# First attention: pairs of q and k exchanged by a permutation product instead of a second projection

### What is the reference?

```python
q = (x @ wq).reshape(b, s, N_HEADS, HEAD_DIM)      # 16 heads of 16
k = (x @ wk).reshape(b, s, N_HEADS, HEAD_DIM)
q = apply_rope(q, cos, sin)      # even, odd -> even*cos - odd*sin, even*sin + odd*cos
k = apply_rope(k, cos, sin)
mask = (j <= i) & (i - j <= WINDOW_PER_SIDE)       # 128
scores = where(mask, einsum('bqhd,bkhd->bhqk', q, k) * scale, min)
out = einsum('bhqk,bkhd->bqhd', softmax(scores), v).reshape(b, s, -1) @ wo
```

### What was edited?

The weights with exchanged columns are gone. After a group has been projected (J), VectorE splits it as it is into two fp32r parts in a new buffer `swapped` and multiplies it by the cosines. A new unit X multiplies both parts on TensorE by a 128x128 permutation matrix that exchanges neighbouring partitions, adding them up in bank 7; VectorE then multiplies the product by the signed sines, adds and splits as before. The list of units changes too: the windowed attention took up to three projection units after each S unit, from the fifth S on for T and J; now it takes one (two for the pairs J1 J and V1 V) from the second S on.

```diff
@@ -204,13 +204,12 @@
 
 
 
-    NJ = 8 if windowed else 4
     rounds = 4 if windowed else 8
     per_group = rounds // 4
     units = 8 if windowed else 16
-    weight = {"Z": 0, "S": 4 if windowed else 2, "O": 5, "O1": 5, "H": 2, "T": 2, "J1": 4, "J": 4, "V1": 4, "V": 4}
+    weight = {"Z": 0, "S": 4 if windowed else 2, "O": 5, "O1": 5, "H": 2, "T": 2, "J1": 4, "J": 4, "X": 2, "V1": 4, "V": 4}
     project = [(k, n, 1) for n in range(2) for k in ("V1", "V")] + [("T", 0, 2), ("T", 1, 2)] \
-        + [(k, j, 2) for j in range(NJ) for k in ("J1", "J")]
+        + [(k, j, 2) for j in range(4) for k in ("J1", "J", "X")[:3 if windowed else 2]]
     others = [("Z", 0, 2)]
     for r in range(rounds):
         for s in range(4):
...
@@ -220,9 +219,10 @@
                 others.append(("H", (r - 1) // per_group - 1, 0))
             others.append(("S", 4 * r + s, 0))
 
-            for _ in range(3 if windowed else 1):
-                if project and 4 * r + s >= (4 if windowed and project[0][2] == 2 else 1):
+            if project and 4 * r + s >= 1:
+                if windowed and project[0][0] in ("V1", "J1"):
                     others.append(project.pop(0))
+                others.append(project.pop(0))
         if r:
             others.append(("O", r - 1, 0))
     others += [("O1", rounds - 1, 0)] + ([("H", 2, 0)] if windowed else []) + [("O", rounds - 1, 0), ("H", 3, 0)]
...
@@ -279,9 +278,9 @@
         ahead_of_all += [then.pop(0)] + maxima[:SPREAD]
         maxima = maxima[SPREAD:]
     ahead_of_all += maxima
-    BANK7 = "TJVH"
+    BANK7 = "TJXVH"
     x_units = lambda plan: sum(k in BANK7 for k, _, _ in plan)
-    LINKS = {"J": 1, "H": 1}
+    LINKS = {"J": 1, "X": 2, "H": 1}
     links = lambda plan: sum(LINKS.get(k, 0) + 2 * (k == "M" and n % UPT == UPT - 1) for k, n, _ in plan)
 
     def first(it, c):
...
@@ -327,6 +326,8 @@
         if windowed:
             rope = sb("rope", [P, 2, SEQ])
             gain = sb("gain", [P, 2, D])
+            swap_in, swap, swapped = sb("swap_in", [P, P]), sb("swap", [P, P], F32R), sb("swapped", [P, 2, SEQ], F32R)
+            loads += [(swap_in[:], w["swap"], weights_in)]
             loads += [(rope[:], w["rope"], weights_in), (gain[:], w["gain"], weights_in),
                       (rows[:, 0:2, :], w["window"], weights_in)]
         pending = row_statistics_and(loads)
...
@@ -506,6 +507,7 @@
             def _(dve):
                 if windowed:
                     dve.wait_ge(weights_in, 16 * NW)
+                    dve.tensor_copy(swap[:], swap_in[:])
                     dve.tensor_copy(window_bf[:], rows[:, 0:2, :]).then_inc(window_ready, 1)
 
                     dve.wait_ge(window_ready, 1)
...
@@ -530,33 +532,37 @@
                                                     ALU.subtract, ALU.mult)
                         ins.then_inc(z_normed, 1)
                     elif kind == "J":
-                        g = n // 2 if windowed else n
-
                         dve.wait_ge(x_done, x + 1)
-                        if windowed and n % 2 == 0:
-                            dve.tensor_tensor(rows[:, 0, :], psum[:, 7, :], rope[:, 0, :], ALU.mult
-                                              ).then_inc(x_free, 1)
+                        if windowed:
+                            link(dve.tensor_copy(swapped[:, 0, :], psum[:, 7, :]))
+                            dve.tensor_tensor(rows[:, 0, :], psum[:, 7, :], rope[:, 0, :], ALU.mult)
+                            dve.tensor_tensor(swapped[:, 1, :], psum[:, 7, :], swapped[:, 0, :].bitcast(F32),
+                                              ALU.subtract).then_inc(x_free, 1)
+                            dve.wait_ge(x_free, x + 1)
                             return
-                        if windowed:
-                            dve.tensor_tensor(rows[:, 1, :], psum[:, 7, :], rope[:, 1, :], ALU.mult
-                                              ).then_inc(x_free, 1)
+
+                        def done(ins):
+                            ins.then_inc(x_free, 1)
                             dve.wait_ge(x_free, x + 1)
-                            link(dve.tensor_tensor(rows[:, 0, :], rows[:, 0, :], rows[:, 1, :], ALU.add))
-
-                            def done(ins):
-                                ins.then_inc(parts_ready, 1)
-                                dve.wait_ge(parts_ready, b * NPJ + g + 1)
-                            whole = rows[:, 0, :]
-                        else:
-                            def done(ins):
-                                ins.then_inc(x_free, 1)
-                                dve.wait_ge(x_free, x + 1)
-                                dve.sem_inc(parts_ready, 1)
-                            whole = psum[:, 7, :]
+                            dve.sem_inc(parts_ready, 1)
 
                         if not first(it, c):
-                            dve.wait_ge(parts_out[g], b * 16)
-                        split(whole, g, b, done)
+                            dve.wait_ge(parts_out[n], b * 16)
+                        split(psum[:, 7, :], n, b, done)
+                    elif kind == "X":
+
+                        dve.wait_ge(x_done, x + 1)
+                        dve.tensor_tensor(rows[:, 1, :], psum[:, 7, :], rope[:, 1, :], ALU.mult).then_inc(x_free, 1)
+                        dve.wait_ge(x_free, x + 1)
+                        link(dve.tensor_tensor(rows[:, 0, :], rows[:, 0, :], rows[:, 1, :], ALU.add))
+
+                        def done(ins):
+                            ins.then_inc(parts_ready, 1)
+                            dve.wait_ge(parts_ready, b * NPJ + n + 1)
+
+                        if not first(it, c):
+                            dve.wait_ge(parts_out[n], b * 16)
+                        split(rows[:, 0, :], n, b, done)
                     elif kind == "M":
                         i = n // UPT
                         k = n + max(i - 1, 0) + (1 if i and n % UPT > UPT // 2 else 0)
...
@@ -637,8 +643,7 @@
                         ins.then_inc(x_done, 1)
                     elif kind in ("J1", "J"):
 
-                        g, swapped = (n // 2, n % 2) if windowed else (n, 0)
-                        col = (g // KD * (2 if windowed else 1) + swapped) * D + (g % KD) * P
+                        col = n * P
                         k = KD - 1
                         if kind == "J1":
                             bank7_free(x)
...
@@ -646,6 +651,11 @@
                         ins = pe.matmul(bank7, wqk[:, k, col:col + P], zT[:, k, :], start=(k == 0), stop=(k == KD - 1))
                         if kind == "J":
                             ins.then_inc(x_done, 1)
+                    elif kind == "X":
+                        bank7_free(x)
+                        for part in range(2):
+                            ins = pe.matmul(bank7, swap[:], swapped[:, part, :], start=(part == 0), stop=(part == 1))
+                        ins.then_inc(x_done, 1)
                     elif kind in ("V1", "V"):
                         i = 1
                         if kind == "V1":
...
@@ -1864,20 +1874,19 @@
     before = (np.arange(P)[:, None] < np.arange(P)[None, :]).astype(np.float32)
     count = np.concatenate([before, np.ones((P, P)), np.tile(np.arange(NE), (P, 1))], 1)
     return {"rope": rope.astype(np.float32), "window": window.astype(np.float32), "count": count.astype(np.float32),
-            "ident": np.eye(P, dtype=np.float32)}
+            "ident": np.eye(P, dtype=np.float32), "swap": np.eye(P, dtype=np.float32)[np.arange(P) ^ 1]}
 
 
 def layouts(i):
 
     i = {k.replace("L0_", ""): np.asarray(v) for k, v in i.items()}
-    swap = np.arange(D) ^ 1
     both = lambda g, b: np.ascontiguousarray(np.broadcast_to(np.stack([g, b])[None], (P, 2, D)))
     fc1 = i["ffn_fc1_w"].transpose(0, 2, 1).reshape(NE, KD, P, EH).transpose(0, 2, 1, 3)
     fc2 = i["ffn_fc2_w"].reshape(NE, KE, P, D).transpose(0, 2, 1, 3)
     wq, wk = i["attn_a_wq"], i["attn_a_wk"]
     return {
         "x": i["attn_a_x"].reshape(NTOK, D),
-        "a_qk": by_rows(np.concatenate([wq, wq[:, swap], wk, wk[:, swap]], 1), KD),
+        "a_qk": by_rows(np.concatenate([wq, wk], 1), KD),
         "a_v": by_rows(i["attn_a_wv"], KD), "a_o": by_rows(i["attn_a_wo"], KD),
         "ln1": both(i["attn_a_ln1_g"], i["attn_a_ln1_b"]), "ln2": both(i["attn_a_ln2_g"], i["attn_a_ln2_b"]),
         "w1": by_rows(padded(i["attn_a_w1"], (D, HIDP)), KD), "w3": by_rows(padded(i["attn_a_w3"], (D, HIDP)), KD),
```

More of the change, by code:

```diff
@@ L367, in attention @@
         chain = pr.sem("chain")
-        NW = 6 if windowed else 3
+        NW = 7 if windowed else 3
         LOADS = 16 * 2 * NPROD * 2
@@ L1809, in build @@
         attention(pr, "a_", True, y_res, stats2, stats["stat"],
-                  {"qk": a["a_qk"], "v": a["a_v"], "o": a["a_o"], "rope": a["rope"], "gain": a["ln1"],
+                  {"qk": a["a_qk"], "v": a["a_v"], "o": a["a_o"], "rope": a["rope"], "gain": a["ln1"], "swap": a["swap"],
```

### What did one profiled run look like?

One profiled execution on the slowest core, in us unless ns is written; L12 is line 12 of the kernel. 1 busy time (PEld: TensorE's weight loads), 2 busy tenths in 40 slices (PEclk: granted clock), 3 DMA queues, 4 the chain that ended last, 5 costly groups with the idle time before them and its releaser, 6 DMA issues. The chain is left out here.

```text
span 2852.9 us, 35859 instructions
## 1 busy us (share of the span) xinstructions
PE 2320.9 (81%) x11872; PEld 1478.0 (52%) x11872; DVE 1528.1 (54%) x3206; ACT 937.9 (33%) x1256; POOL 665.0 (23%) x602
## 2 busy tenths in 40 slices
PE   0788999989878884799995478888889933599997
PEld 0234444445557673688884133333333333488886
DVE  7444555545355554455553567777676434455553
ACT  0012222223421110355552014454444711355543
POOL 2011000110024332344552200000000026354543
PEclk9879999999988997899997659999997965799999
DMA  4534442243032101234324533332332051243422
GB/s 133 96 60 69 76 73 53 50 61 66 2 135 45 45 27 28 79 74 104 69 27 92 103 50 75 76 69 57 75 67 31 2 150 30 58 104 69 104 30 27
DMA packets 132644, 188.31 MB, mean 66 GB/s; under 512 B 36846, under 2 KB 82318, under 8 KB 128272
## 3 DMA queue, kind: packets, MB, share of 16 engines
q1 hardware_dynamic: 101776, 156.45, 24.2%
q0 software_dynamic: 30720, 29.99, 7.1%
HBM read 120.50 MB, written 69.60 MB: 67 GB/s over the span
## 5 line engine op out<-in xcount | busy, mean ns | idle before, releaser
L571 DVE TENSOR_REDUCE b_row_max<-banks 128x1 f32<-128x512 f32 x512 | 334.6, 687 | 123.9 <-PE banks L683 110.5
L492 ACT ACTIVATE b_probs<-banks 128x1024 f32<-128x1024 f32 x256 | 254.4, 1025 | 297.3 <-PE banks L719 296.0
L568 DVE TENSOR_REDUCE a_row_max<-banks 128x2 f32<-128x512 f32 (+1 forms) x256 | 157.6, 623 | 236.9 <-PE banks L677 232.7
L492 ACT ACTIVATE a_probs<-banks 128x1024 f32<-128x1024 f32 x128 | 130.1, 1024 | 360.7 <-PE banks L712 360.6
L683 PE MATMUL banks<-b_k_stack,b_q_stack 48*128 48x512 f32 x512 | 224.7, 543 | 26.8 <-DVE b_row_max L571 26.5
L683 PEld LDWEIGHTS banks<-b_k_stack,b_q_stack 48*128 48x128 f32 x512 | 86.7, 201 | 248.7 <-DVE b_row_max L571 220.8
L1299 PE MATMUL banks<-n_rowsT,n_fc_parts 128*128 128x512 f32 x768 | 182.8, 394 | 2.1 <-DVE n_rowsT L1199 2.1
L1299 PE MATMUL banks<-m_rowsT,m_fc_parts 128*128 128x512 f32 x768 | 182.3, 393 | 2.1 <-DVE m_rowsT L1199 2.1
L646 PE MATMUL banks<-a_zT,a_wqk 128*128 128x512 f32 x256 | 152.9, 692 | 31.7 <-DVE a_rows L537 20.3
L1314 PE MATMUL banks<-n_hid_parts,n_fc_parts 128*128 128x512 f32 x768 | 178.3, 391 | 0.0
L1314 PE MATMUL banks<-m_hid_parts,m_fc_parts 128*128 128x512 f32 x768 | 178.2, 391 | 0.0
(11 more groups left out here) (234 smaller groups left out, 4003.0 us busy)
## 6 DMA issues: line engine op xcount, KB each, us to landing
qk_parts<-a_parts SPq DMA_DIRECT2D x32, 512.0 KB, 2.8
m_fc<-in_fc SPq DMA_DIRECT2D x16, 1024.0 KB, 7.6
qk_parts<-b_parts SPq DMA_DIRECT2D x32, 512.0 KB, 2.8
n_fc<-in_fc SPq DMA_DIRECT2D x16, 1024.0 KB, 7.2
a_q_stack<-qk_parts SPq DMA_DIRECT2D x96, 128.0 KB, 5.6
a_k_stack<-qk_parts SPq DMA_DIRECT2D x96, 128.0 KB, 8.5
b_q_stack<-qk_parts SPq DMA_DIRECT2D x96, 128.0 KB, 4.4
b_k_stack<-qk_parts SPq DMA_DIRECT2D x96, 128.0 KB, 7.0
```

The lines of the kernel that those rows point to most:

```text
L492: act.activation(probs[:, r % 2, s, :], psum[:, 2 + 2 * (n % 2):4 + 2 * (n % 2), :].rearrange("p a c -> p (a c)"), ACT.Exp, scale=SCALE).t ...
L568: ins = dve.tensor_reduce(row_max[:, i, h:h + 3:2], scores, AX.X, ALU.max)
L571: ins = dve.tensor_reduce(row_max[:, i, h:h + 1], psum[:, k % 2, :], AX.X, ALU.max)
```

### How long did it take before?

| | |
|---|---|
| times of three runs | 2848.8, 2874.67, 2877.1 us |
| profiled execution | 2854.65 us, span 2852.9 us |
| TensorE, VectorE, ScalarE, GpSimd busy over the span | 81%, 54%, 33%, 23% |
| first attention | about 72 to 740 us of the span |
| there, 300 to 400 us: TensorE, VectorE, ScalarE busy | 91.11, 54.37, 26.77 us of 100, granted clock 1.00 |
| there, 100 to 200 us | 79.07, 39.63, 10.53 us of 100, granted clock 0.71 |

### What did the forecast say?

TensorE was taken to set the first attention's pace. Per step 5.6 (work) + 1.5 (waits) - 1 (VectorE) = 6.1 us, 37 us over six steps, so 2875 - 37 = 2838 us, range 2808 to 2862.

### Did it help?

Slower: a run takes 1.3% more time than it did.

The changed kernel took 2894.12 us (median of 19 runs, 2874.17 to 2906.51) against 2853.64 us for the kernel before (19 runs, 2833.39 to 2880.28): a ratio of 1.0132, with a 95% interval from 1.0103 to 1.0162. All ratios here compare fast runs only, so they can differ a little from the quotient of the medians. The kernel is slower, where 2838 us was forecast.

The account below looks back on a forecast made before the run.

Parts of the forecast that it names:

- What bounds the stage: First attention, steady part: TensorE sets the pace, busy 91% while VectorE is busy 54%.
- What goes and comes on TensorE: Each step: eight fp32 matmuls, 7.8 us, give way to eight one-pass fp32r matmuls, 2.2 us; TensorE work falls 5.6 us.
- The waits of the projections: First attention: most of 18.9 us idle for VectorE to free the bank should go, about 1.5 us a step.
- the way to the other side: VectorE's longer hold makes TensorE wait over 1.6 us per group, clock lower for longer: about 2885 us; slower by over 1%: 0.05.
- VectorE's new work: Each step: cast and subtraction add 4.5 us on VectorE, which has room; score matmuls' waits for their bank give back 1 us.
- The part ahead of the steps: First two sequences, projected ahead: two matmuls saved against two casts, two subtractions and a handoff, near even: 0.
- The time it started from: Whole kernel before the change: 2875 us, from which the forecast gain of 37 us was taken.

### Why was the prediction wrong?

**What bounds the stage.** Said: TensorE sets the pace of the first attention, busy 91% of it. Right: with the units placed better, less work on TensorE made the kernel faster (with the exchange three score units earlier in the list 2815.18 us, ratio 0.9884).

**What goes and comes on TensorE.** Said: eight fp32 matmuls of 0.97 us go and eight one-pass fp32r matmuls come at 2.2 us in all, 5.6 us less a step. Borne out: two exchange matmuls took 0.58 us from start to the next start, 2.3 us for the four groups of a step. The net was seen where no new wait hid it: with the exchange three score units earlier in the list, five steps took 390.9 us against 420.5 before, a gain of 5.9 us a step where 6.1 had been summed up (the first of them gained 4.6). TensorE's busy time in them fell by 30.8 us, so all of that gain is work, and none is waits.

**The waits of the projections.** Said: projection and exchange now stand in separate slots, so most of the waits for VectorE go, 1.5 us a step. Of the 18.9 us that it read as waits for VectorE, its row gives VectorE 9.7 + 6.3 = 16.0. In the changed kernel the old ones went: 9.1 us (5.2 + 3.9) for VectorE's products in five steps, and none of that kind after. But 8.4 us came back in the same stretch, as a projection now stands behind the transposition of the heads in the same PSUM bank, 1.7 us each time. In the fastest kernel, with the exchange three score units earlier, exchange and projections waited 17.2 us for VectorE in five steps, so there this term did not come true.

**The step that failed.** The forecast took the new order of the units for a pure gain and priced only the units themselves. It asked nothing of what follows the last of them. Its q and k parts go out to HBM and come back as the score stacks, and in the changed kernel the last group is finished after the thirteenth score unit of sixteen, not the tenth. The stack loads of one boundary keep the DMA engines full for about 24 us in either kernel; they began at 246.15 us instead of 239.57 and so ended some 6 us later, at about 270 instead of 264 us. The small loads of the row maxima, which TensorE needs to begin the next sequence, were issued at 260.91 us, into the middle of them, and TensorE stood 8.17 us for them instead of 1.77. From 60 to 740 us their median time from issue to landing (the last number) rose from 4.0 us in the kernel before

```profile
a_q_stack<-a_maxT POOLq DMA_DIRECT2D x28, 16.0 KB, 4.0
```

to 9.9 us in the changed one:

```profile
a_q_stack<-a_maxT POOLq DMA_DIRECT2D x28, 16.0 KB, 9.9
```

The longest took 11.4 us, where none took over 5.0 before. TensorE stood 30.6 us for them in five steps after and 8.6 before. They are issued by GpSimd and the stack loads by SyncE. The Trainium skill says under "DMA: Bandwidth & Descriptors", in "Issuing engines are not separate DMA queues", that DMAs run on the same 16 engines and interleave whichever engine started them; the trace agrees: the loads that GpSimd issued landed late behind those of SyncE, with the DMA engines moving 139 GB/s from 265 to 270 us while TensorE did nothing.

**What made it dear.** By work and waits alone five steps would have become some 7 us shorter: 5 x 5.6 = 28 us less work, and 30.6 - 8.6 + 8.4 - 9.1 = 21.3 us more waiting. They became 448.1 - 420.5 = 27.6 us longer. The other 34 us or so are the clock's, an estimate by this difference. By busy time it would be 41 us: TensorE was busy 12.9 us longer where 28 us less were due. Behind the waits the granted clock of TensorE fell to its lower level: 0.50 in the profile's rows, 1.2 GHz, from 275 to 280 us and again from 325 to 350 us. Over five steps it was 0.85 where it had been 0.98. TensorE's busy time rose from 382.36 to 395.23 us. The Trainium skill describes such falls in "TensorE: Matmul & The Clock Gate", section "HAM oscillation — how this bites in real kernels", as the effect of waits for DMA on a matmul kernel; the 8.17 us wait for the maxima with the clock at 0.50 behind it agrees. It fell behind four of the five waits of 1.67 us as well, and that counts. With the heads' transposition alone moved out of the projections' way the clock rose to 0.90 and the kernel took 2866.82 us (ratio 1.0074, interval 1.0041 to 1.0108, which just touches the changed kernel's 1.0103 to 1.0162). The prediction had named a lower clock as the way to the other side, with 2885 us and a chance of 0.05. The price came near 2894.12 us by luck, as the waits it tied it to, on VectorE, were not those that came, and the chance was far too small.

**VectorE's new work.** Said: it has room, 1 us a step is given back. In the changed kernel the score products waited only 1.9 us in five steps for VectorE to take the row maxima out of their bank; with the exchange three score units earlier it was 6.0 us, near the 1 us a step. The room is a matter of distance, though. With the same operations but the units taken by the old rule, the exchange right behind its projection, TensorE waited 38.4 us in 32 pieces for VectorE from 263 to 740 us, the clock fell to 0.73 and the kernel took 2973.05 us (1.0415).

**The part ahead of the steps.** Said: near even. Borne out: the sum of the first sequence was written at 263.30 us after and 263.73 us before.

**The time it started from.** The forecast took its gain off 2875 us, the median of three runs. The median of 19 was 2853.64 us, from which the same sum gives 2817 us. That the start was 21 us too high made the forecast miss by 56 us instead of 77.

**The main cause, outright.** The slowdown comes from where the change put its units: the last of them so late that the stack loads, and the row maxima behind them, were late, and a projection right behind the heads. The exchange product is not needed for it. The old operations in the changed kernel's list took 2908.77 us, 1.0202 of the kernel before. The new operations with the last exchange three score units earlier, and no projection right behind the heads, took 2815.18 us, 0.9884 of it. The list of the kernel before did not suit the new operations either (1.0415). The two waits were taken away one by one. Moving the heads alone took the ratio from 1.0132 to 1.0074. Loading the maxima ahead of the second half of the stacks cut TensorE's wait for them from 44.1 to 5.9 us but brought 17.4 us of waits for that half, and the kernel stayed at 2886.49 us (1.0112), which doesn't part it from the changed kernel. With the heads moved and the maxima loaded first in one kernel the ratio was 1.0059, so the late loads' own share in time is not shown by itself, nor how it splits between the waits and the clock behind them.

### What carries over to other kernels?

When a change thins out a producer, follow its last product to the consumer's wait. Units moved later in a step can make the large transfers behind them late, until a small load on the critical path lands late behind these. A unit that shares a PSUM bank needs some distance, in other engines' work, from the one before it; too little costs more than the wait, because TensorE's clock may fall behind it. Try the new operations and the new order apart before judging either.

### What did the runs show of the hardware that was not expected?

TensorE's lower clock outlasts its cause. From 325 to 330 us and from 345 to 350 us in the changed kernel it stayed at 0.50 with TensorE busy 5.00 of 5.00 us in both, after a wait of 1.67 us that ended at 324.89 us. The length of a wait alone does not decide it. Of the five waits of 1.67 us four were followed by the lower clock and one, which ended at 509.22 us, was not; in the kernel before a wait of 2.15 us that ended at 597.87 us was followed by it and one of 1.91 us that ended at 349.56 us was not. In the kernel with the exchange right behind its projection, whose waits for VectorE were 2 us or less but many, the mean clock of five steps was 0.73, lower than where waits of 8 to 10 us came once a step (0.90, in the kernel with the heads moved). Here many short waits went with a lower clock than few long ones.

A cast of 128x512 to fp32r that reads PSUM took VectorE 685 ns and one that reads SBUF 427 ns, while subtractions took 681 ns from PSUM and 693 ns from SBUF. The Trainium skill says in "VectorE: DVE Perf Modes", section "Why PSUM operands drop a tier", that an fp32 operand in PSUM holds an operation to the slowest mode; the cast's two times agree. The forecast had priced the new cast by the SBUF row, 0.26 us a group too low.
